# Experts on sorted tokens: 15 register-addressed tiles of 128 rows per slot in place of nine dense passes

## The chip, the cores and the metric

The kernel runs on one core of a Trainium2 chip. The core has a matrix engine (PE, with its weight loads shown apart as PEld), a vector engine (DVE), an activation engine (ACT), a general engine (POOL) and an engine that only issues transfers (SP). They run side by side and hand work to each other by semaphores. The metric is the device time of one launch in microseconds, as the median over several runs. Lower is better.

## What is computed

Two layers over x of shape (8, 512, 128), in float32. Each layer is: layer norm with a modulation, an attention, a residual, layer norm with a modulation, a feed-forward part, a residual. The change touches only the feed-forward part of layer 0, a mixture of experts. Cut to that:

```python
def _ffn(x, gw, uw, dw):
    return jax.nn.silu(x @ gw.T) * (x @ uw.T) @ dw.T
T, E, TOP_K = 4096, 8, 2                    # tokens, experts, experts of one token
shared = _ffn(xf, shared_gate, shared_up, shared_down)      # weights 352 x 128
probs = jax.nn.softmax(xf @ gate_w.T, axis=-1)
topw, topi = jax.lax.top_k(probs, TOP_K)
topw = topw / (topw.sum(-1, keepdims=True) + 1e-20)
comb = zeros((T, E)).at[arange(T)[:, None], topi].add(topw)
routed = sum over e of _ffn(xf, expert_gate[e], expert_up[e], expert_down[e]) * comb[:, e:e+1]
return shared + routed
```

So of the eight experts a token needs two, and the shared one.

## The kernel before

A short first part loads all weights and computes the modulation. Then a loop runs four turns. A turn works on two batch elements of 512 tokens, called slots 0 and 1. Activations lie transposed in SBUF, 128 features on the partitions and 512 tokens along the row (`X`, `Hh`, `G`, `XC`, `SQ`, one of each per slot). A turn is: `attention(0)`, `moe()`, `attention(1)`, two `local_layer`s, and an end in which the next turn's first steps are mixed. Each engine has these functions once, and each runs its own instructions in the order in which they are written. A semaphore wait holds everything behind it on its engine.

`moe()` has 54 units: two slots, nine experts (number 0 is the shared one), and three pieces of the hidden width 352 (`CH` = 128, 128, 96). A unit m is, on PE, a gate product (L873) and an up product (L880) of 512 columns into PSUM banks 0/1 or 2/3 by turns, and then the down product of unit m-1 (L861), which accumulates in bank 4 (slot 0) or 5 (slot 1). ACT takes Silu of the gate bank (L1123), DVE multiplies it with the up bank (L1438). Before each routed expert's three units POOL multiplies the slot's tokens with the expert's routing weights (L1598). These come from `comb` through DRAM, broadcast to 128 partitions by SP (L602). All 512 tokens pass through all nine experts.

Between the units stand small steps on PSUM banks 6 and 7, listed by `schedule` under the unit's number. They are the end of slot 1's attention (`ot`, `ob`, `y`, and the layer norm `lc`, `ls`, `lb`), slot 1's routing (`g` are the logits, L754 on PE and L1343 to L1364 on DVE; `c` turns `comb` around, L758), and the first steps of layer 1 for slot 0 (`lc` ... `hb`). From unit 41 on there are 32 products `a` (L730), three to a unit. They are scores of layer 1's first two head groups, of which DVE takes row maxima (L1311). The function `early` puts them between a unit's own products. Slot 0's `g` and `c` stand inside `attention(0)`, at positions (6, 1) and (7, 0) of its 8 by 4 grid. In attention, a score product is L801 on PE (exponentiated at L1101 on ACT), a score for maxima is L788 on PE (L1397 on DVE), and a product with the values is L817. `attention(1)` on PE starts when slot 1's residual (L1427) is there.

SP's transfers are also in one order: for layer 1 it writes slot 0's query and key parts (L566, six transfers), reads rows of ones (L575), and reads the parts back for four head groups (L586, 16 transfers). `link` on DVE makes an operation wait for the one before.

## Time and profile before

| | us |
|---|---|
| median of 3 runs | 3224.49 |
| lowest and highest | 3206.31 and 3236.93 |
| the profiled execution's own time | 3210.82 |
| its span in the profile | 3209.0 |
| PE busy in the span | 2613.6 (81%) |
| DVE busy | 1806.1 (56%) |
| ACT busy | 1655.5 (52%) |
| POOL busy | 406.1 (13%) |

The profile is one execution. The page gives each engine's busy time, a strip of the span in 40 slices, the chain of work that ended last, and groups of instructions by line. Views of the trace give the instructions in order of time, the busy time of each engine in chosen stretches, and the transfers. A float32 product shows as two pairs of weight load and matmul, so a row "x2" on PE is one such product.

### The profile page before, as it was taken

How to read it: one execution, taken by the hardware profiler on the slowest of the kernel's cores; microseconds unless marked ns; L12 is line 12 of the kernel's file. 1: busy time of each engine (PE TensorE's matmuls, PEld its weight loads, DVE VectorE, ACT ScalarE, POOL GpSimd, SP SyncE). 2: the span in 40 equal slices, each digit the busy share in tenths (PEclk: the TensorE clock that was granted, in tenths of full speed). 3: DMA queues.
4: the chain of work that ended last, by engine and by line, in shares of the span. 5: the costliest groups of instructions: out<-in, count | busy, mean ns of one | idle time of the engine just before them, and what ended most of it. 6: DMA issues, size and time to landing. Idle time of an engine off the chain costs nothing. (4 is left out here: it accounts for less than half of the span.)

```text
span 3209.0 us, 37205 instructions
## 1 busy us (share of the span) xinstructions
PE 2613.6 (81%) x12382; PEld 1126.9 (35%) x12382; DVE 1806.1 (56%) x3953; ACT 1655.5 (52%) x3650; POOL 406.1 (13%) x379
## 2 busy tenths in 40 slices
PE   2789988777688998777868899878787899887777
PEld 1224322445322432253522342235452233224444
DVE  2753575655493358556458236764737624657463
ACT  0452256766364326676626433666753632467574
POOL 0101101221000100213001110030301011003120
PEclk9789988898797998889869899899987889889998
DMA  4200110000110011000011020100002001000000
GB/s 167 59 26 24 51 36 6 1 1 4 52 41 21 24 51 41 1 1 1 4 52 41 24 65 7 41 1 1 1 7 78 20 31 55 25 17 1 1 1 30
DMA packets 67480, 88.86 MB, mean 28 GB/s; under 512 B 10848, under 2 KB 45664, under 8 KB 66848
## 3 DMA queue, kind: packets, MB, share of 16 engines
q1 hardware_dynamic: 67280, 86.36, 8.7%
q8 instruction: 106, 1.74, 0.2%
q14 instruction: 94, 0.77, 0.1%
HBM read 56.57 MB, written 28.97 MB: 27 GB/s over the span
## 5 line engine op out<-in xcount | busy, mean ns | idle before, releaser
L1101 ACT ACTIVATE stage_memory<-banks 128x512 f32<-128x512 f32 x1024 | 543.9, 600 | 412.3 <-PE banks L801 409.1
L1397 DVE TENSOR_REDUCE mx<-banks 128x1 f32<-128x512 f32 x896 | 559.7, 682 | 129.3 <-PE banks L788 127.1
L801 PE MATMUL banks<-stage_memory 51*128 51x512 bf16 x1024 | 357.1, 443 | 48.7 <-ACT stage_memory L1101 42.5
L817 PE MATMUL banks<-stage_memory 128*16 128x512 f32 x2048 | 323.5, 710 | 75.0 <-ACT stage_memory L1115 74.5
L788 PE MATMUL banks<-stage_memory 48*128 48x512 bf16 x896 | 340.2, 462 | 37.8 <-DVE mx L1397 17.3
L1123 ACT ACTIVATE stage_memory<-banks 128x512 f32<-128x512 f32 (+1 forms) x216 | 128.1, 595 | 420.6 <-PE banks L873 420.1
L1438 DVE TENSOR_TENSOR stage_memory<-stage_memory,banks 128x512 f32<-128x512 f32 (+1 forms) x216 | 147.4, 685 | 327.4 <-PE banks L880 321.5
L1564 POOL TENSOR_TENSOR rs<-ve,mhalf 128x4 f32<-128x4 f32 x49 | 49.3, 1007 | 1720.2 <-DVE ve L1265 1720.2
L1194 ACT ACTIVATE stage_memory<-banks,lm,nrm 128x192 f32<-128x192 f32 (+1 forms) x512 | 248.9, 513 | 0.2
L861 PE MATMUL banks<-stage_memory,mw 128*128 128x512 f32 (+1 forms) x432 | 228.6, 611 | 18.1 <-DVE stage_memory L1438 18.1
L873 PE MATMUL banks<-H,mw 128*128 128x512 f32 (+1 forms) x432 | 228.8, 611 | 3.1 <-issue 3.1
L1574 POOL TENSOR_TENSOR stage_memory<-stage_memory,tab 128x512 f32<-128x512 f32 x128 | 162.8, 1272 | 384.4 <-ACT stage_memory L1152 364.1
L880 PE MATMUL banks<-stage_memory,mw 128*128 128x512 f32 (+1 forms) x384 | 201.6, 607 | 0.0
L1508 DVE TENSOR_REDUCE lm<-banks 128x4 f32<-128x768 f32 (+1 forms) x128 | 112.4, 878 | 146.1 <-PE banks L950 145.8
L788 PEld LDWEIGHTS banks<-stage_memory 48*128 48x128 bf16 x896 | 66.3, 98 | 298.8 <-DVE mx L1397 177.0
L919 PE MATMUL banks<-fw,SH 128*128 128x512 f32 x256 | 140.8, 633 | 20.1 <-DVE SH L1389 17.0
L801 PEld LDWEIGHTS banks<-stage_memory 51*128 51x128 bf16 x1024 | 68.6, 98 | 235.6 <-ACT stage_memory L1101 152.3
L1598 POOL TENSOR_TENSOR stage_memory<-H,stage_memory 128x512 f32<-128x512 f32 x64 | 80.7, 1266 | 509.0 <-PE banks L880 350.1
L1464 DVE TENSOR_TENSOR stage_memory<-banks,tab 128x512 f32<-128x512 f32 x128 | 85.2, 666 | 98.6 <-ACT stage_memory L1152 98.2
L768 PE MATMUL banks<-G,fw 128*128 128x512 f32 (+1 forms) x192 | 115.2, 700 | 30.5 <-DVE stage_memory L1374 13.2
L985 PE MATMUL banks<-stage_memory 128*64 128x128 f32 x1024 | 101.3, 298 | 40.2 <-ACT stage_memory L1177 30.8
L950 PE MATMUL banks<-stage_memory 64*128 64x192 f32 (+1 forms) x1024 | 129.0, 377 | 0.0
(193 smaller groups left out, 4198.9 us busy)
## 6 DMA issues: line engine op xcount, KB each, us to landing
stage_memory<-scr_parts SPq DMA_DIRECT2D x256, 96.0 KB, 2.6
stage_memory<-scr_comb SPq DMA_DIRECT2D x64, 256.0 KB, 3.6
scr_parts<-stage_memory SPq DMA_DIRECT2D x34, 384.0 KB, 2.6
scr_parts<-stage_memory SPq DMA_DIRECT2D x34, 256.0 KB, 2.9
mw<-in_moe_w SPq DMA_DIRECT2D x1, 4900.0 KB, 20.9
scr_parts<-stage_memory SPq DMA_DIRECT2D x34, 128.0 KB, 2.8
fw<-in_ffn_w SPq DMA_DIRECT2D x1, 3114.0 KB, 27.1
stage_memory<-m SPq DMA_DIRECT2D x192, 4.0 KB
```

The source lines that it names most:

```text
L788: mm(bank[i % 3][:, :], *score_operands(n, s), start=True, stop=True).then_inc(a_mm, 1)
L801: mm(bank[(3, 4, 6)[v % 3]][:, :], kst[rows_k, n, pair, t * 128:(t + 1) * 128], qst[rows_k, n, pair, :], start=True, stop=True).then_inc(s ...
L817: r = mm(bank[5][32 * hh:32 * hh + 16, :], vaug[u][:, t, GRP * g + hh, :], pt[(v + k) % PTB], start=(t == 0), stop=(t == NT - 1))
L861: mm(bank[4 + u][:, :], MW("d")[0:CH[c], (3 * e + c) * 128:(3 * e + c + 1) * 128], hd[u][m % 2][0:CH[c], :], start=(e == 0 and c == 0), st ...
L873: mm(bank[p][0:CH[c], :], MW("g")[:, w:w + CH[c]], Hh[u][:, :], start=True, stop=True) \
L880: mm(bank[p + 1][0:CH[c], :], MW("u")[:, w:w + CH[c]], src, start=True, stop=True) \
L919: mm(bank[m % 16 % 3][:, :], SH[u][:, t * 128:(t + 1) * 128], FW(n, d), start=True, stop=True).then_inc(f_main, 1)
L1101: fn(pt[v % PTB], bank[(3, 4, 6)[v % 3]][:, :], ACT.Exp, scale=float(DH) ** -0.5) \
L1194: fn(pr[w % 3][:, par, j, 64 + lo:256], bank[2 * (w % 2) + par][:, j * 192 + lo:j * 192 + 192], ACT.Exp, scale=nrm[:, u, 1, t, h:h + 1], b ...
L1397: nc.vector.tensor_reduce(mx[n % 2][:, c:c + 1], bank[i % 3][:, :], axis=AX.X, op=ALU.max).then_inc(a_mx, 1)
L1438: tt(hd[u][m % 2][0:c, :], sl[u][m % 2][0:c, :], bank[2 * (m % 2) + 1][0:c, :], ALU.mult) \
L1574: tt(heads(xt[m % 2]), heads(raw2[m % 2]), tab[:, d, 2 * (n == "k"), t, :].unsqueeze(1).to_broadcast([128, LH, LD]), ALU.mult) \
```

## The change

The routed experts work on sorted tokens. Per slot, the 1024 pairs of a token and a chosen expert are laid out by expert, each expert's part filled up to whole tiles of 128 rows; 15 tiles are always enough (`TILES`), and all 15 are always computed. The shared expert stays dense.

- Routing (DVE step `g`) leaves `chosen` and `sent` in place of `comb`. PE step `c` counts by products with a triangular matrix and a matrix of ones. DVE step `c` makes of it each pair's row number `place_i`, and each tile's expert as a column offset `tile_i`: 14 operations, nearly each of which waits for the one before, the row numbers being ready after the ninth. `c` of slot 0 stands at (6, 3) now.
- PE step `ht` turns the tokens to row form. POOL writes them with 8 indirect transfers of 128 rows of 512 bytes into DRAM (`rows_apart`), SP reads the sorted rows back in 4 transfers (`rows_back`), PE turns them again (`xt`, four tiles to a step, ACT copies).
- A tile is a gate and an up product of 352 columns with the tile's rows stationary and weights at a register's offset moving, then Silu on ACT, the product on DVE, three transposes on PE, a copy on ACT, three down products of 128 columns into bank 5, and a copy on DVE. The unit order is 15 tiles of slot 0, 3 + 3 shared units, 15 tiles of slot 1 (`MOE_ORDER`), 36 units in all. The turns of unit m-1 and the down products of unit m-2 stand behind unit m's gate and up.
- PE reads the offsets into registers, five at a time (`experts_of`): ahead of the first tile of a slot, and behind gate and up of tiles 4 and 9.
- SP writes the tiles' outputs in 3 transfers per slot (`tiles_out`), POOL gathers them back to token order with 8 indirect transfers (`rows_together`), DVE weighs them (`z`), and PE adds and turns them (`co`), from which DVE updates `X`.
- The 32 score products `a` all stand behind the last unit now, with `z` and `co` of slot 1 after the first 28.
- Added once: 10 transfers that zero the sorted buffer (SP, in the first part). Added per turn: a reset of POOL's transfer semaphores. Taken away: POOL's 16 multiplications and SP's 16 broadcasts and 2 writes of `comb`.

```diff
+EW = 2 * HID + 3 * 128
+TILES = 2 * S // 128 + E - 1
+BATCH = 4
+FETCH = 5
+MOE_ORDER = [("tile", 0, k) for k in range(TILES)] + [("shared", u, c) for u in range(SLOTS) for c in range(3)] + \
+    [("tile", 1, k) for k in range(TILES)]
@@ schedule
-    att[0][(6, 1)] = [("g", 0)]
-    att[0][(7, 0)] = [("c", 0)]
-    moe = {k + 1: steps for k, steps in enumerate(way_out(0))}
-    moe.update({10: [("g", 1)], 13: [("c", 1)], 29: [("lc", 2, 0)], 30: [("ls", 2, 0)], 31: [("lb", 2, 0)],
-                32: [("p", 1, 0, 0), ("p", 1, 0, 1), ("hs", 0)], 33: [("v", 1, 0)], 34: [("hr", 0)],
-                35: [("hb", 0, 0), ("hb", 0, 1)]})
-    for k in range(32):
-        moe.setdefault(41 + k // 3, []).append(("a", 1, k // 16, k % 16))
-    moe[53] = [("m", 1, 0)]
+    att[0][(6, 1)] = [("g", 0), ("ht", 0)]
+    att[0][(6, 3)] = [("c", 0)]
+    moe = {k: steps for k, steps in enumerate(way_out(0))}
+    moe[1].append(("xt", 0, 2))
+    moe[3].append(("xt", 0, 3))
+    moe.update({6: [("g", 1)], 7: [("ht", 1)], 9: [("c", 1)], 22: [("z", 0)], 23: [("co", 0)], 24: [("lc", 2, 0)],
+                25: [("ls", 2, 0)], 26: [("lb", 2, 0)], 27: [("p", 1, 0, 0), ("p", 1, 0, 1), ("hs", 0)],
+                28: [("v", 1, 0)], 29: [("hr", 0)], 30: [("hb", 0, 0), ("hb", 0, 1)]})
+    for q in range(4):
+        moe[17 + q] = [("xt", 1, q)]
+    moe[MOE_UNITS + 2] = [("a", 1, k // 16, k % 16) for k in range(32)] + [("m", 1, 0)]
+    first = [("xt", 0, 0), ("xt", 0, 1)]
+    moe[MOE_UNITS + 2][28:28] = [("z", 1), ("co", 1)]
@@ SP
+                    rows_back(0)
+                    for i in range(3):
+                        tiles_out(0, i)
+                    rows_back(1)
+                    for i in range(2):
+                        tiles_out(1, i)
                     attention(1)
...
@@ PE, moe
+                            for i in range(k, k + FETCH):
+                                expert[u, i] = nc.tensor.value_load(tile_i[u][0:1, i:i + 1], min_val=EW, max_val=E * EW)
...
+                            if m >= 2:
+                                pe.wait_ge(mo_hd, m - 1)
+                                if MOE_ORDER[m - 2][0] == "tile":
+                                    pe.wait_ge(mo_ht, tile_count(m - 1))
+                            if kind == "tile":
...
+                                mm(bank[p][:, 0:HID], xgt[u][:, k, :], MW("e")[:, bass.ds(expert[u, k], HID)],
+                                   start=True, stop=True).then_inc(mo_g, 1)
+                                mm(bank[p + 1][:, 0:HID], xgt[u][:, k, :], MW("e")[:, bass.ds(expert[u, k] + HID, HID)],
+                                   start=True, stop=True).then_inc(mo_u, 1)
+                                if k % FETCH == FETCH - 1 and k + 1 < TILES:
+                                    experts_of(u, k + 1)
...
@@ POOL
+                        for t in range(NT):
+                            for j in range(2):
+                                nc.gpsimd.indirect_dma_start(
+                                    scr_x[u], bass.IndirectOffsetOnAxis(place_i[u][:, j * NT + t:j * NT + t + 1], 0),
+                                    htok[u][:, t, :], None).then_inc(rows_out[u], 16)
...
+                        pool.wait_ge(y_out[u], 16 * 3)
+                        for t in range(NT):
+                            for j in range(2):
+                                nc.gpsimd.indirect_dma_start(
+                                    yg[u][:, j, t, :], None,
+                                    scr_y[u], bass.IndirectOffsetOnAxis(place_i[u][:, j * NT + t:j * NT + t + 1], 0)) \
+                                    .then_inc(y_in[u], 16)
```

How the order moves on the engines. First PE, in the middle of `moe()`, before: two units of slot 0 (gate, up, down of the one before) and the routing step `g` of slot 1 (L754).

```order
L873 MATMUL banks<-H0,mw 128x512
L880 MATMUL banks<-stage_memory,mw 128x512
L861 MATMUL banks<-stage_memory,mw 128x512
L754 MATMUL banks<-mw,H1 128x8 x4
L873 MATMUL banks<-H0,mw 96x512
L880 MATMUL banks<-stage_memory,mw 96x512
L861 MATMUL banks<-stage_memory,mw 128x512
```

The same engine after the change, tile 8 of slot 0: each ISA row computes an address, then come gate (L951), up (L953), three transposes of tile 7 (L973) and three down products of tile 6 (L992).

```order
L951 ISA
L951 MATMUL banks<-mw,stage_memory 128x352
L953 ISA
L953 MATMUL banks<-mw,stage_memory 128x352
L973 MATMUL banks<-cst,stage_memory 128x128 x2
L973 MATMUL banks<-cst,stage_memory 96x128
L992 ISA
L992 MATMUL banks<-mw,stage_memory 128x128
L992 ISA
L992 MATMUL banks<-mw,stage_memory 128x128
L992 ISA
L992 MATMUL banks<-mw,stage_memory 128x128
```

A unit of three products of 512 columns became a tile of two of 352, three transposes and three of 128. Behind the up product of tiles 4 and 9 stand the register loads; here those of tile 4, of which two of the five are shown.

```order
L953 ISA
L953 MATMUL banks<-mw,stage_memory 128x352
L936 TENSOR_LOAD G0
L936 ISA x2
L936 TENSOR_LOAD G0
L936 ISA x2
```

The loads are instructions of PE's own queue, and the transposes of the tile before stand behind them. Second, PE near the end of `moe()` before, with the score products (L730) between the units' products.

```order
L873 MATMUL banks<-H1,mw 128x512
L730 MATMUL banks<-stage_memory 128x512
L880 MATMUL banks<-stage_memory,mw 128x512
L730 MATMUL banks<-stage_memory 128x512
L861 MATMUL banks<-stage_memory,mw 128x512
L730 MATMUL banks<-stage_memory 128x512
```

After the change the same place reads as follows: the last tile's down product (L992), 28 score products (L784), `co` of slot 1 (L830), four more scores, and the maxima's transpose.

```order
L992 ISA
L992 MATMUL banks<-mw,stage_memory 128x128
L784 MATMUL banks<-stage_memory 128x512 x28
L830 MATMUL banks<-cst,stage_memory 128x128 x8
L784 MATMUL banks<-stage_memory 128x512 x4
L791 MATMUL banks<-cst,mx0 16x128
```

The scores left the units and stand behind them. Third, SP between the two attentions, after the change: the end of slot 1's rows in (L650), the first two thirds of its tiles out (L657), then layer 1's parts (L615), the ones (L624), the parts back (L635), and only then the last third of slot 1's tiles.

```order
L650 DMA stage_memory<-scr_x1 128x4x128 x3
L650 DMA stage_memory<-scr_x1 128x3x128
L657 DMA scr_y1<-stage_memory 128x5x128 x2
L615 DMA scr_parts<-stage_memory 128x3x512
L615 DMA scr_parts<-stage_memory 128x2x512
L615 DMA scr_parts<-stage_memory 128x512
L615 DMA scr_parts<-stage_memory 128x3x512
L615 DMA scr_parts<-stage_memory 128x2x512
L615 DMA scr_parts<-stage_memory 128x512
L624 DMA stage_memory<-in_ones 3x4096 x2
L635 DMA stage_memory<-scr_parts 48x1024 x16
L657 DMA scr_y1<-stage_memory 128x5x128
```

Slot 1's last tiles out stand behind 24 other transfers, and its rows in (as the diff shows) behind all of slot 0's tiles out.

## Rows read from the trace of the kernel before

**Rows 1.** The page: busy time, share of the span, instructions of each engine
```profile
PE 2613.6 (81%) x12382; PEld 1126.9 (35%) x12382; DVE 1806.1 (56%) x3953; ACT 1655.5 (52%) x3650; POOL 406.1 (13%) x379
```

**Rows 2.** The four moe stages: start:end, length, PE, PEld, DVE, ACT, POOL, clock, DMA
```profile
231.50:406.60 175.10, 169.21 (x441) 69.20 (x441) 75.95 (x142) 49.66 (x79) 22.51 (x20) 1.00 0.13 37
1014.10:1192.60 178.50, 172.57 (x442) 70.52 (x442) 75.92 (x142) 49.67 (x79) 22.53 (x20) 0.98 0.12 36
1798.20:1973.40 175.20, 169.24 (x442) 69.29 (x442) 75.93 (x142) 49.70 (x79) 22.55 (x20) 1.00 0.12 37
2580.50:2759.10 178.60, 172.66 (x441) 70.48 (x441) 75.94 (x142) 49.71 (x79) 22.58 (x20) 0.98 0.12 36
```

**Rows 3.** PE in order of time, in moe: start, duration, line (start to start counts)
```profile
279.16 1.02 PE L873 MATMUL banks<-H,mw 128*128 128x512 f32 x2
...
281.74 1.02 PE L873 MATMUL banks<-H,mw 128*96 128x512 f32 x2
...
318.67 0.95 PE L700 MATMUL banks<-cst,SQ 128*128 128x1 f32 x8
319.48 1.10 PE L873 MATMUL banks<-H,mw 128*128 128x512 f32 x2
...
322.13 0.60 PE L704 MATMUL banks<-cst,rs 128*128 128x128 f32 x4
322.57 1.02 PE L873 MATMUL banks<-H,mw 128*96 128x512 f32 x2
...
331.81 1.06 PE L712 MATMUL banks<-aw,H 128*128 128x128 f32 x8
332.70 1.02 PE L873 MATMUL banks<-H,mw 128*128 128x512 f32 x2
```

**Rows 4.** All engines in order of time, units 41 to 51 with score products
```profile
354.49 1.02 PE L873 MATMUL banks<-H,mw 128*96 128x512 f32 x2
355.44 0.39 PE L730 MATMUL banks<-stage_memory 48*128 48x512 bf16 x1
...
399.14 1.02 PE L873 MATMUL banks<-H,mw 128*128 128x512 f32 x2
```

**Rows 5.** Groups of lines and shapes, 195 to 415 us
```profile
L1311 DVE TENSOR_REDUCE mx<-banks 128x1 f32<-128x512 f32 x32 | 22.0, 688 | 11.5 <-PE banks L730 11.5
L1123 ACT ACTIVATE stage_memory<-banks 128x512 f32<-128x512 f32 x36 | 21.4, 596 | 69.9 <-PE banks L873 69.8
L1598 POOL TENSOR_TENSOR stage_memory<-H,stage_memory 128x512 f32<-128x512 f32 x16 | 20.2, 1266 | 123.4 <-PE banks L880 86.3 <-PE banks L817 37.1
L1123 ACT ACT_TABLE_LOAD x3 | 3.8, 1283 | 0.1
L1427 DVE SCALAR_TENSOR_TENSOR X<-banks,modu,X 128x512 f32<-128x512 f32 x2 | 1.5, 750 | 0.0
```

**Rows 6.** Line 558: SP's register instructions ahead of its loop-addressed transfer
```profile
L558 SPq FUSED_REGOPS  x8: 46/47/55, 78.6 to 3145.9; - x8
```

**Rows 7.** All engines in order of time, end of attention(0)
```profile
204.63 0.18 DVE L1358 RECIPROCAL G<-G 128x4 f32<-128x4 f32 x1
204.84 0.17 DVE L1359 TENSOR_TENSOR G<-G 128x8 f32<-128x8 f32 x1
...
210.54 1.03 PE L801 MATMUL banks<-stage_memory 51*128 51x512 bf16 x3
...
211.83 0.60 PE L801 MATMUL banks<-stage_memory 51*128 51x512 bf16 x1 [0.26 <-ACT stage_memory L1101]
...
215.17 1.01 PE L758 MATMUL banks<-cst,G 128*8 128x128 f32 x4
```

**Rows 8.** Transfers by line: size each, median us from issue to landing
```profile
stage_memory<-scr_parts SPq DMA_DIRECT2D x256, 96.0 KB, 2.6
scr_parts<-stage_memory SPq DMA_DIRECT2D x34, 384.0 KB, 2.6
scr_parts<-stage_memory SPq DMA_DIRECT2D x34, 256.0 KB, 2.9
```

**Rows 9.** Engines' busy time in one stretch at the end of attention(0), columns as in rows 2
```profile
200.00:230.00 30.00, 23.41 (x106) 5.13 (x109) 6.45 (x35) 16.03 (x32) 0.00 (x0) 0.72 0.10 36
```

**Rows 10.** SP's issues and PE in order of time, 338 to 357 us
```profile
338.11 0.60 PE L724 MATMUL banks<-XC,selb 96*128 96x512 bf16 x2
...
342.99 3.85 SPq L566 DMA_DIRECT2D scr_parts<-stage_memory  x6
...
349.08 1.70 SPq L586 DMA_DIRECT2D stage_memory<-scr_parts  x4
```

**Rows 11.** All engines in order of time, the first part
```profile
1.20 0.42 SPq L398 DMA_DIRECT2D stage_memory<-in_cT  x1
...
32.10 0.21 ACT L411 ACTIVATE stage_memory<-stage_memory 128x16 f32<-128x16 f32 x1 [30.08 <-DMA fw<-in_ffn_w]
...
46.93 0.17 DVE L460 TENSOR_SCALAR mod<-mod 128x8 f32<-128x8 f32 x1
```

More of the change, by code:

```diff
@@ L199, in schedule @@
         if l == 0:
-            for m in range(54):
+            order += first
+            for m in range(MOE_UNITS + 3):
                 order += moe.get(m, [])
@@ L228, in schedule @@
         k += 1
-    return start, att, moe, lp, lw, end, where, before
+    return start, att, first, moe, lp, lw, end, where, before
 def adaln_kernel(nc, x, consts, sel, ones, att_w, moe_w, ffn_w, vec, cT, wmod, out):
```

387 lines of the change are left out of this document (260 added, 127 removed).

## The prediction

> **What bounds the kernel now.** I read the busy times first: PE is at 81%, every other engine at 56% or less [rows 1]. Then the stage that changes: the four `moe()` stages take 175.1 to 178.6 us, 707.4 in all, so 176.9 a turn, and PE is busy for nearly all of it at a granted clock of 0.98 to 1.00, which is the 2.4 GHz level, while DVE is busy for 76 us and ACT for 50 [rows 2]. So PE's work is the stage's length, and less of it is worth its full time until a wait takes its place. The unit in PE's order of time: from one gate product to the next is 281.74 - 279.16 = 2.58 us for three products of 512 columns, 0.86 each [rows 3]. Where three score products are mixed into a unit, eleven units take 399.14 - 354.49 = 44.65 us, 16.3 more than 11 x 2.58, so a score costs 0.51 us there [rows 4]. The old stage is then 54 x 2.58 = 139.3, 32 x 0.51 = 16.3, and 21.3 for all steps and waits.
>
> **The new stage, per turn.**
>
> *Tiles.* A product of 352 columns is 0.86 x 352/512 = 0.59. Four float32 transposes take 0.44 before the next product starts (0.11 each), four products of 128 columns 0.89 (0.22 each) [rows 3]. A tile is 2 x 0.59 + 3 x 0.11 + 3 x 0.22 = 2.17 us of PE. The next-but-one gate waits for ACT's copy of the turned tile. That copy is 0.6 us for 512 columns [rows 5], 0.45 for 384, and beside it PE has the 0.66 of down products, so it is just covered. Should that cover fail whole, the tile is 2.8. Five address computations are 46 ns each where SP runs them [rows 6], in PE's queue mostly ahead of the array. I take 2.4. 30 tiles: 72.0; bounds 65 to 84. Six shared units: 15.5. DVE and ACT have about 1 us of work per tile each, so neither becomes the bound.
>
> *Steps.* The 21.3 are carried over. New: eight `xt` of four transposes at 0.43 (3.4), `ht` of slot 1 (0.4), `c` of slot 1 with eight products of few columns at 0.20 (from the 0.81 of four such [rows 3]) for the old 0.4 (1.2), `co` of slot 0 with eight products at 0.22 (1.8). Together 6.8. Their DVE work (14 small operations spaced 0.21 us [rows 7], 3 us) fits into a unit or two of DVE's slack.
>
> *Register loads.* 30 per turn, six batches of five. No row shows one. Below, the register instruction of 46 ns [rows 6]; above, an engine that fetches its own table, 1.28 us [rows 5]. Between them stands a chained DVE operation on a few SBUF numbers, 0.21 us from start to start [rows 7]. A load must read SBUF and come back, and two checks stand behind it, so I take 0.5. A batch is 2.5. The queue of the array covers 1.17 (gate and up) in the four middle batches and 1.7 behind the shared unit: 2.5 + 4 x 1.33 + 0.8 = 8.6. Bounds 0 and 32 (at 1.28: 6.4 + 4 x 5.2 + 4.7). *(The Trainium skill, "Runtime: NRT & Kernel Launch", section "Instruction fetch mechanics", gives about 200 ns per register loaded from outside. By it a middle batch is 1.0 us and hidden, the term nearly 1, and the time some 30 us lower than my sum. No run here shows it yet.)*
>
> *Indirect transfers.* 8 per slot and direction on POOL, in three chains. Let p be the time POOL needs for one. The nearest rows are POOL's own operation over 128 rows, 1.27 [rows 5], and below it a pause of nothing; above, 2.6 if each waited for the landing of the last [rows 8]. I take 1.2. (a) Slot 0's rows out: `c` falls between the score products at 210.5 and 211.8 [rows 7], plus 2 us of products, at a granted clock that averages 0.72 there [rows 9], and nine operations at 0.21 gives 215.4; then 8p, 2.6 landing, 3.0 for the way back: 221.0 + 8p against 231.5, where the stage starts [rows 2]. Free up to p = 1.3. (b) Slot 0's outputs: 3.3 out (0.4 to issue [rows 11], 2.9 to land [rows 8]), 8p, 2.6, against four shared units with an `xt` each (12.0), a batch, and two tiles to unit 22, 17.2 in all. Free up to 1.4. (c) Slot 1's last outputs stand on SP behind 24 transfers. From `hb` on PE to the first part read back are 349.08 - 338.11 = 11.0 us, and three more groups of 1.8 and the last one end at 18.2 [rows 10]; the last tile comes about 15 us after `hb` (five tiles and the drain), so these outputs leave 3.2 late; then 3.3 + 8p + 2.6, against 28 scores at 0.7 = 19.6. Free up to 1.3. At 1.2 all is hidden.
>
> *The end.* The 32 scores lose their cover. A maximum is 0.688 us [rows 5] and two banks alternate, so PE's product and the handovers lie beside it: 0.7 each, 22.4 (bounds 19 to 24). Draining the last tile (Silu, product, turns, copy, down, copy) 3.0. `z` is two rows' length of DVE 0.7 = 1.4, `co` 1.8, the update of X 0.75 [rows 5], handovers 0.3: 4.2.
>
> *Clock and small handovers* where PE idles in a batch or a drain: 4.
>
> Sum: 72.0 + 15.5 + 21.3 + 6.8 + 8.6 + 22.4 + 3.0 + 4.2 + 4 = 157.8, so -19.1. Outside the stage: slot 0's `ht` and heavier `c` in attention(0), about 2, and the reset of semaphores, 1 (bounds 0 and 5). That is -16 a turn, -64 in four. The zeroing transfers once at the start end 10 x 0.42 + 2.9 = 7.1 us after the weights have landed at 32.1; DVE's setup there runs to 46.9 [rows 11], so they cost nothing, or 7 if that cover were gone. What POOL and SP lose (22.5 us of POOL's time a turn [rows 2]) was not on the path: 0.
>
> Against the profiled execution, 3210.8 - 64 = 3147. The median of the runs shown is 13.7 higher, so I forecast 3160, a gain of 2.0%. A measurement of this kernel can tell about 1% from no change.
>
> **Rivals.**
>
> *Register loads as dear as a table fetch.* At 1.28 us the batches cost 32 instead of 8.6, and PE stands for 5 us at a time, with some 2 us more at the 1.2 GHz level: +25 a turn, 3261, slower. For: the next instructions read the register, so loads can't overlap, and `turn` and `down` queue behind them. Against: one word is less than a table. It decides at 30(v - 0.5) = 16, v = 1.03 us.
>
> *Indirect transfers slower than their cover.* Beyond p = 1.33 all three chains grow by 8p each. At 2.0 that eats the 16, so 3224, no change; at 2.6 it is +30 a turn, 3280. For: 128 separate rows each, and nothing in the trace shows a POOL transfer. Against: consecutive transfers don't depend on each other. *(The Trainium skill, "DMA: Bandwidth & Descriptors", section "Anatomy of one DMA — SWDGE (gpsimd) path", puts a fixed 2.0 us on a transfer issued from GpSimd, plus bytes over 436 GB/s; 64 KB would be an estimated 2.15, and if that were paid one after the other the time would be about 3239. It rests on waiting for receipts, which eight in flight could share.)*
>
> *The tile runs at latency, not at PE's work.* With 2.8 a tile the gain loses 12 a turn: 3208, no change. For: cover and copy are equal to 0.2 us. Against: two tiles are in flight.
>
> *Cheap loads and tight tiles.* Loads hidden and 2.2 a tile: another 14 a turn, 3104.
>
> **Chances.** The forecast 0.45, cheap loads and tight tiles 0.12, the tile at latency 0.10, transfers slower than their cover 0.15 (half of it within 1%), dear loads 0.18. So faster by over 1%: 0.57; within 1%: 0.19; slower by over 1%: 0.24. The range reaches from a little below the fast case to the slow ones without their far ends: 3090 to 3275. The forecast's own range is 3120 to 3190.
>
> **What would show it.** Tiles: gate to gate (L951) 2.2 to 2.6 us within a batch. Loads: behind the up product of tiles 4 and 9 a gap of 1.3 us before the transposes (L973); 5 us is the first rival. Transfers: 16 indirect issues of one slot spaced 1.2 us, and no wait of the first `xt`, of `z` or of `co`; a wait there that grows with their spacing is the second. End: DVE's maxima at 0.7, back to back. POOL's multiplications gone and nothing shorter for it. If the stages come out at 158 but the turns don't shorten, attention(1) or the turn's end took it, which would make the forecast wrong in a place that I priced at 3 us.

## The result, and the profile after

| | before | after |
|---|---|---|
| median, us (16 runs each) | 3225.3 | 3201.3 |
| lowest and highest | 3206.3, 3236.9 | 3184.8, 3215.1 |
| the profiled execution's own time | 3210.8 | 3184.8 |
| its span | 3209.0 | 3183.1 |

The ratio is 0.9928, with an interval of 0.9908 to 0.9948: 24 us or 0.7% less, where 64 us or 2.0% were forecast. By the prediction's own bound that is "within 1%", which had a chance of 0.19 (the parts that it names, 0.10 and half of 0.15, make 0.175). The range of 3090 to 3275 holds the time, the forecast's own range of 3120 to 3190 does not. The profiled execution after is the fastest of its 16, 16.5 us under the median; the one before is 14.5 under its own, so the two can be set side by side. Medians here and below are over all executions, while ratios leave out those that ran in a slower state of the chip, which changes the reading of one kernel only, near the end.

The page's busy times, to set beside [rows 1]:

```profile
PE 2495.2 (78%) x13166; PEld 1201.8 (38%) x13166; DVE 1802.6 (57%) x4113; ACT 1670.0 (52%) x3730; POOL 450.1 (14%) x443
```

PE lost 118 us of work in the whole span, and the span only 26. The four `moe()` stages, from the first `xt` to attention(1)'s first product, with the columns of [rows 2]:

```profile
237.70:401.27 163.57, 134.97 (x621) 85.41 (x622) 71.81 (x168) 53.53 (x99) 26.26 (x28) 0.88 0.17 48
1015.70:1181.39 165.69, 139.38 (x622) 87.30 (x622) 72.15 (x168) 53.53 (x99) 26.26 (x28) 0.85 0.17 48
1790.60:1956.53 165.93, 138.32 (x622) 87.21 (x622) 72.24 (x168) 53.53 (x99) 26.27 (x28) 0.86 0.18 48
2568.80:2734.27 165.47, 138.22 (x621) 87.22 (x622) 72.37 (x168) 53.53 (x99) 26.29 (x28) 0.86 0.17 48
```

The mean is 165.2 us. Before it was 176.9, so the stage gives 11.7 a turn where 19.1 were forecast. The clock column is the second reading: 0.98 to 1.00 before, 0.85 to 0.88 now. Part of PE's saved work came back as the same products at 1.2 GHz. The waits of PE in turn 1's stage (engine and line, who is waited for, us in total, times, longest):

```profile
PE banks L951 <- ACT stage_memory L1264: 4.6, 2, 3.7
PE banks L973 <- issue: 3.9, 2, 1.9
PE banks L973 <- DVE stage_memory L1612: 3.5, 3, 1.4
PE banks L951 <- issue: 3.1, 2, 2.8
...
PE banks L830 <- DVE stage_memory L1559: 2.0, 1, 2.0
PE banks L784 <- DMA stage_memory<-scr_parts: 1.8, 1, 1.8
PE banks L825 <- DMA stage_memory<-scr_x: 1.7, 1, 1.7
PE banks L980 <- DVE X L1622: 1.6, 1, 1.6
```

Most of "issue" is the register loads. Two waits name a DMA, which the prediction had priced at nothing, and a wait of 1.6 us, also missing from the prediction, stands at the first shared unit of slot 1. Its down product waits until DVE (L1622) has taken slot 0's shared sum out of bank 4.

The longest single wait, 3.7 us (3.1 to 3.7 in the four turns), has to do with neither loads nor transfers:

```profile
358.30 0.85 PE L951 MATMUL banks<-mw,stage_memory 128*128 x2 [3.69 <-ACT stage_memory L1264]
```

It is the step `hb` of layer 1. From 351.4 to 358.1 DVE and ACT work through it by turns, and in ACT's order the tile's Silu and its copy (L1264) stand behind it. The dense stage had the same stop at 2.8 us (its down product at 345.80), so it came in with the 21.3 us that the prediction carried over. With single register loads it grows to 4.7, and none of the experiments takes it away.

PE in order of time (start, duration, line): a tile with a routing step (L808) behind its products, slot 0's loads behind tile 9, and undisturbed tiles:

```profile
261.99 0.76 PE L951 MATMUL banks<-mw,stage_memory 128*128 x2
...
264.17 0.96 PE L808 MATMUL banks<-mw,H 128*128 128x8 f32 x8
264.99 0.84 PE L951 MATMUL banks<-mw,stage_memory 128*128 x2
...
272.02 0.85 PE L951 MATMUL banks<-mw,stage_memory 128*128 x2
272.72 0.76 PE L953 MATMUL banks<-mw,stage_memory 128*128 x2
275.41 0.55 PE L973 MATMUL banks<-cst,stage_memory 128*128 128x128 f32 x3 [1.94 <-issue]
...
278.47 1.52 PE L951 MATMUL banks<-mw,stage_memory 128*128 x2
279.78 1.38 PE L953 MATMUL banks<-mw,stage_memory 128*128 x2
...
284.88 0.85 PE L951 MATMUL banks<-mw,stage_memory 128*128 x2
...
287.42 0.85 PE L951 MATMUL banks<-mw,stage_memory 128*128 x2
...
289.97 0.85 PE L951 MATMUL banks<-mw,stage_memory 128*128 x2
```

An undisturbed tile takes 2.50 to 2.55 us (forecast 2.4, PE's work 2.17), but only some seven of the thirty are undisturbed. A tile with a step behind it takes the step and 2.18 to 2.28: here 3.00 from gate to gate, of which the step has 0.82 (264.99 - 264.17). Behind up of tile 9 stands a gap of 1.94 (forecast 1.3), and 3 us later a gate and an up product take 1.31 and 1.17 from start to start where they take 0.69 and 0.59 otherwise. One batch of loads, line 936 (durations min/median/max, first and last start):

```profile
L936 PEldq TENSOR_LOAD <-G x5: 293/297/308, 272.2 to 274.8; - x5
L936 PEldq FUSED_REGOPS  x5: 146/146/151, 272.5 to 275.1; - x5
L936 PEldq SEQ_ASSERT  x5: 18/18/18, 272.7 to 275.3; - x5
```

The three durations add to 0.46 us, but five loads start over 2.6 us: 0.65 from one to the next, so 3.3 for a batch and not 2.5. (The Trainium skill, "Runtime: NRT & Kernel Launch", section "Instruction fetch mechanics", has about 200 ns a register for a TENSOR_LOAD, and speaks of loads from HBM. These come from SBUF, and the trace does not agree: 0.30 for the row alone, 0.65 to the next.)

POOL, with durations and landing of the rows out, and their spacing:

```profile
218.71 1.22 POOL L1778 DMA_INDIRECT scr_x<-XC,G  x1 [23.69 <-DVE G L1524]
220.24 0.96 POOL L1778 DMA_INDIRECT scr_x<-XC,G  x1 [0.30 <-issue]
221.50 0.96 POOL L1778 DMA_INDIRECT scr_x<-XC,G  x1 [0.30 <-issue]
...
scr_x<-XC,G POOLq DMA_INDIRECT x64, 2.2
```

1.26 us from one to the next (forecast 1.2). (The 2.0 us of the Trainium skill, "DMA: Bandwidth & Descriptors", section "Anatomy of one DMA — SWDGE (gpsimd) path", fit the 2.2 to landing. Since the transfers start each 1.26, their landing times overlap, and what the prediction feared, that they be paid one after the other, is not so.) SP's queue shows where the two DMA waits come from:

```profile
285.17 14.35 SPq L657 DMA_DIRECT2D scr_y<-stage_memory  x2
299.56 2.45 SPq L650 DMA_DIRECT2D stage_memory<-scr_x  x4
...
361.10 0.36 SPq L657 DMA_DIRECT2D scr_y<-stage_memory  x1
361.50 4.59 SPq L615 DMA_DIRECT2D scr_parts<-stage_memory  x6
```

Slot 1's indirect writes are issued at 291.4 and land 2.2 later, but SP reads the rows back only at 299.56, behind `tiles_out(0, 2)`, which waits for tile 14. And `hb`'s parts, which DVE had finished at 358.05, stand behind `tiles_out(1, 1)`, which waits for slot 1's tile 9, and leave at 361.50.

The end of the stage:

```profile
391.00 1.22 PE L784 MATMUL banks<-stage_memory 48*128 48x512 bf16 x2 [0.17 <-DVE mx L1454]
394.23 3.50 PE L830 MATMUL banks<-cst,stage_memory 128*128 128x128 f32 x16 [2.01 <-DVE stage_memory L1559]
...
400.37 0.28 PE L791 MATMUL banks<-cst,mx 128*16 128x128 f32 x1 [0.21 <-DVE mx L1454]
401.27 0.58 PE L860 MATMUL banks<-stage_memory 48*128 48x512 bf16 x1 [0.63 <-DVE mx L1454]
404.76 0.58 PE L873 MATMUL banks<-stage_memory 51*128 51x512 bf16 x1 [2.90 <-DMA stage_memory<-m]
```

Maxima come each 0.695 us, as forecast. `co` takes 3.5 us at 1.2 GHz (forecast 1.8), and attention(1)'s first exponentiated score (L873) starts 3.5 us after its first product (L860), because it needs the maxima's rows; in the dense kernel that is 1.9 to 2.1.

### The profile page after: what moved, and what is told of

Same layout as the page of the kernel before. It is cut to its first block and busy times, and to the rows that moved or that the text cites. A ratio compares the mean times of both kernels' runs of the same rounds, so it can differ in the third digit from the quotient of the medians.

```text
span 3183.1 us, 40248 instructions
## 1 busy us (share of the span) xinstructions
PE 2495.2 (78%) x13166; PEld 1201.8 (38%) x13166; DVE 1802.6 (57%) x4113; ACT 1670.0 (52%) x3730; POOL 450.1 (14%) x443
## 5 line engine op out<-in xcount | busy, mean ns | idle before, releaser
L1232 ACT ACTIVATE stage_memory<-banks 128x512 f32<-128x512 f32 x1024 | 544.0, 600 | 525.8 <-PE banks L873 522.3
L873 PE MATMUL banks<-stage_memory 51*128 51x512 bf16 x1024 | 357.7, 445 | 52.8 <-ACT stage_memory L1232 41.3
L889 PE MATMUL banks<-stage_memory 128*16 128x512 f32 x2048 | 332.5, 730 | 74.2 <-ACT stage_memory L1246 74.2
L860 PE MATMUL banks<-stage_memory 48*128 48x512 bf16 x896 | 338.4, 459 | 42.9 <-DMA stage_memory<-scr_parts 21.6
L1612 DVE TENSOR_TENSOR stage_memory<-stage_memory,banks 128x352 f32<-128x352 f32 (+1 forms) x144 | 78.9, 548 | 241.3 <-PE banks L953 143.6
L860 PEld LDWEIGHTS banks<-stage_memory 48*128 48x128 bf16 x896 | 66.4, 98 | 301.0 <-DVE mx L1573 177.5
L873 PEld LDWEIGHTS banks<-stage_memory 51*128 51x128 bf16 x1024 | 68.3, 98 | 242.1 <-ACT stage_memory L1232 155.3
L1258 ACT ACTIVATE stage_memory<-banks 128x352 f32<-128x352 f32 (+1 forms) x144 | 69.9, 485 | 150.8 <-PE banks L951 125.1
L951 PE MATMUL banks<-mw,stage_memory 128*128 x240 | 112.3, 554 | 30.8 <-ACT stage_memory L1264 16.8
L1293 ACT ACTIVATE stage_memory<-banks 128x512 f32<-128x512 f32 x128 | 76.0, 594 | 100.4 <-PE banks L1041 100.3
L1088 PE MATMUL banks<-cst,stage_memory 128*128 128x128 f32 x512 | 128.1, 309 | 0.0
L1701 DVE TENSOR_SCALAR stage_memory<-stage_memory,lrec 128x192 f32<-128x192 f32 (+1 forms) x512 | 124.8, 308 | 4.5
```

The costliest lines, as they stand in the source:

```text
L860: mm(bank[i % 3][:, :], *score_operands(n, s), start=True, stop=True).then_inc(a_mm, 1)
L873: mm(bank[(3, 4, 6)[v % 3]][:, :], kst[rows_k, n, pair, t * 128:(t + 1) * 128], qst[rows_k, n, pair, :], start=True, stop=True).then_inc(s ...
L889: r = mm(bank[5][32 * hh:32 * hh + 16, :], vaug[u][:, t, GRP * g + hh, :], pt[(v + k) % PTB], start=(t == 0), stop=(t == NT - 1))
L951: mm(bank[p][:, 0:HID], xgt[u][:, k, :], MW("e")[:, bass.ds(expert[u, k], HID)], start=True, stop=True).then_inc(mo_g, 1)
L1088: r = nc.tensor.transpose(bank[4][:, a:a + 128], pr[w % 3][:, par, j, 128:256], ident)
L1232: fn(pt[v % PTB], bank[(3, 4, 6)[v % 3]][:, :], ACT.Exp, scale=float(DH) ** -0.5) \
```

## Experiments

All were timed beside the kernel before. Ratios are to it, and the changed kernel's is 0.9928. 0.001 is 3.2 us. A difference between two of these kernels is the difference of their ratios.

A median carries the two attention stages too, and these differ from turn to turn. In the profiled executions of the changed kernel and the fourteen kernels made from it, attention(0), the same in all, took between 148.1 and 155.9 us in the 60 turns. So medians that are some 15 us apart can mislead on a small edit, and the `moe()` stage, from the first `xt` to attention(1)'s first product, is read beside them. It is much steadier:

| kernel | stage, mean of four turns | to the changed kernel |
|---|---|---|
| changed | 165.2 (163.6 to 165.9) | |
| no loads; one; three; ten in a row | 149.8; 150.4; 156.2; 195.4 | -15.3; -14.8; -9.0; +30.2 |
| order on SP | 163.3 | -1.8 |
| maxima's rows early | 165.8 | +0.7 |
| turns in bank 4 | 159.3 | -5.9 |
| indirect transfers slowed | 167.3 | +2.1 |
| one load, order on SP | 146.4 | -18.8 |
| one load, order on SP, bank 4 | 144.5 | -20.6 |
| all five edits | 141.9 | -23.3 |
| all five, five loads in a row | 153.8 | -11.3 |
| scores filled | 168.5 | +3.4 |
| all five, scores filled | 145.5 | -19.6 |

### Register loads

Left out (constant column offsets):

```diff
-    expert[u, i] = nc.tensor.value_load(tile_i[u][0:1, i:i + 1], min_val=EW, max_val=E * EW)
+    expert[u, i] = EW * (1 + i % E)
```

> The changed kernel without its register loads: every tile takes a constant column offset (1 + k mod 8 experts), so the products have the same sizes and the outputs are another mixture. The changed kernel stands at 3201 (0.993 of before). Theory: the loads cost what the gaps of its trace show, 2.8 + 1.1 + 1.9 + 0.3 + 1.4 + 1.9 = 9.4 us a turn, and some 2 us more of products at 1.2 GHz right behind a gap, less 1 to 2 that the routing chain of DVE takes over: -10 a turn, 3161 (0.980). Rival: the gaps lie over waits that would stand there anyway (ACT's table load at the first tile, DVE behind the routing step), so only some 4 a turn goes: 3185 (0.988).

Measured 3130.3, ratio 0.9731 (0.9696 to 0.9766): 64 us less, 16 a turn, well over the theory's 10.

One at a time:

```diff
-    for i in range(k, k + FETCH):                     # 5
+    for i in range(k, k + 1):
...
-    if k % FETCH == FETCH - 1 and k + 1 < TILES:
+    if k + 1 < TILES:
```

> The 30 register loads of a turn stay, but one at a time: behind the gate and up products of a tile stands the load for the next one, where the changed kernel has five in a row behind every fifth tile. Leaving all loads out was worth 63 us (16 a turn). Theory: a single load of 0.46 us hides beside the 1.17 us of products queued on the array, and what costs is the five in a row, by their gaps and by the products at 1.2 GHz behind them; what stays is the first load of each slot and 0.1 us a tile of address work: -12 a turn against the changed kernel, 3153 (0.978). Rival: a load stops the engine wherever it stands, 30 x 0.46 = 14 a turn: 3195 to 3201 (0.992 or more).

Measured 3134.2, ratio 0.9720 (0.9700 to 0.9740): 67 us less with every load still there. The loads themselves are all but free (the stage is 150.4 us with them and 149.8 without); five in a row cost 67 us.

Three in a row, the same lines with 3:

> The changed kernel with three register loads in a row behind every third tile, in place of five behind every fifth. A load takes 0.65 us, so three take 2.0, of which 1.17 lie beside queued products: eight gaps of about 0.8 and two at the slots' starts, some 7 us a turn against 9.4. Theory: a gap costs more than its length only where it is long enough to bring products at 1.2 GHz behind it, and 0.8 is not; then the 7.5 us of slowed products a turn go as well: -9 to -10 a turn, 3163 (0.981). Rival: what counts is the sum of the gaps, and the price goes down as 7 to 9.4: -4 a turn, 3185 (0.988).

Measured 3162.1, ratio 0.9806 (0.9762 to 0.9850), as the theory had it. Ten in a row, each load done twice:

> The changed kernel with each register load done twice, so ten in a row where it has five. Leaving the loads out was worth 16 us a turn, of which its trace shows 9.4 as gaps; the rest is taken to be products at 1.2 GHz behind each gap. Theory: the six gaps grow by 2.3 us each, and what lies behind each gap stays as it is: +14 to +15 a turn, 3259 (1.011). Rival: the time at 1.2 GHz grows with the gap, so that each us of gap costs 1.7 as in the first experiment: +23 a turn, 3295 (1.022).

Measured 3310.9, ratio 1.0269 (1.0226 to 1.0312): 27 us a turn, the rival's time and more, but not by its price. I had put 0.46 us on a load; in this trace the gaps grow by 3.3 a batch (to 6.07, 4.32, 5.20, 3.44, 4.65 and 5.36), 20 a turn, so each us of gap cost 1.4 and not 1.7. What goes beyond the gaps is the clock. Turn 2 from the first `xt` to the first score, one row each of the changed kernel, of ten, three and one in a row, and of none:

```profile
1015.70:1152.30 136.60, 116.23 (x573) 80.57 (x574) 49.08 (x132) 53.53 (x99) 18.57 (x20) 0.92 0.15 45
```
```profile
1046.60:1213.30 166.70, 125.25 (x573) 88.98 (x574) 49.10 (x132) 53.79 (x100) 18.55 (x20) 0.86 0.13 37
```
```profile
1013.50:1140.00 126.50, 108.91 (x572) 75.89 (x572) 48.89 (x132) 53.53 (x99) 18.56 (x20) 0.99 0.17 49
```
```profile
1008.30:1130.20 121.90, 107.79 (x573) 76.23 (x574) 48.90 (x132) 53.58 (x99) 18.57 (x20) 0.99 0.17 51
```
```profile
1006.60:1128.20 121.60, 107.36 (x573) 76.56 (x574) 48.77 (x132) 53.52 (x99) 18.56 (x20) 0.97 0.17 51
```

The products are the same in all five. With ten, five, three and one load in a row PE is busy for 125, 116, 109 and 108 us, and the granted clock is 0.86, 0.92, 0.99 and 0.99. So of the 14.7 us that batches of five cost in this stretch, 8.4 are products at 1.2 GHz and 6.3 are idle time (less than the gaps' 9.4, since `hb`'s stop grows from 3.1 to 4.7 without them). With three in a row the loads' gaps are 1.0 us or less, but for the one ahead of the first tile (1.1 to 1.3), and of the loads' gaps only that one has slowed products behind it, in three of the four turns. The other slowed tiles of that kernel stand behind `hb`'s stop of 4.7.

### Order on SP, and the maxima's rows

```diff
-    for i in range(3): tiles_out(0, i)
-    rows_back(1)
-    for i in range(2): tiles_out(1, i)
+    tiles_out(0, 0); tiles_out(0, 1)
+    rows_back(1)
+    tiles_out(0, 2); tiles_out(1, 0)
...
     parts_out(l, 0)
+    tiles_out(1, 1)
```

(the last two lines are at the start of attention(1).)

> SP's order alone: slot 1's sorted rows are read back ahead of slot 0's last tile outputs, and layer 1's parts of slot 0 are written ahead of slot 1's second tile outputs. In the changed kernel the rows' read stands 6 us behind a transfer that waits for tile 14, and the parts' writes 3.4 us behind one that waits for slot 1's tile 9. Theory: PE's waits for the sorted rows (1.7 us) and for the parts (1.2 to 1.8) both go, -3.2 a turn, 3188 (0.989). Rival: the sum of slot 0's shared part on DVE or the last tile's drain is late next, and half of it stays: -1.5 a turn, 3195.

Measured 3185.4, ratio 0.9885 (0.9852 to 0.9919), 14 us less by the ratios, which leave some 13 either way. Both DMA waits are gone from the list of waits, but of their 3.3 us a turn only 1.8 left the stage, which is what the rival had. The rest of the 14 no trace shows: the profiled execution (3186.6) is no shorter than the changed kernel's (3184.8), since its attention(0) took 4.1 us a turn more and its attention(1) 2.9 less.

```diff
-    32 x a, m
+    17 x a, m, 15 x a
```

> The step that turns the maxima of layer 1's first head group and sends them off stands behind the 17th of the 32 score products and not behind the 32nd. In the changed kernel PE waits 3.4 us from its first product of attention(1) to the first one that needs these rows, in each turn. Theory: that wait is a part of the lost gain, since the 54-unit stage hid half of it (1.9 there): it goes to about 0.3, -3 a turn, 3189 (0.989). Rival: DVE is the bound between the scores and attention(1), so its four small operations (1.2 us) only move: -2 a turn or less, 3193 or more.

Measured 3197.2, ratio 0.9928 (0.9896 to 0.9959): nothing that can be told from noise. The wait for the rows is gone in its trace (0.1 for 3.5), and from the first score to the first exponentiated one turn 1 takes 29.3 us where it took 31.6, but attention(0) is longer in three of its four turns. Inconclusive for the kernel, clear for the wait.

### The tile's pace

```diff
-    transpose(bank[2 * (m % 2)][...], hd[...])        # PE, and ACT's copy from there
+    transpose(bank[4][...], hd[...])
...
-    if MOE_ORDER[m - 2][0] == "tile":
-        pe.wait_ge(mo_ht, tile_count(m - 1))
```

(the last two lines are ahead of the gate product of unit m), with waits for bank 4 ahead of the turns and of the first shared unit.

> The three turns of a tile go into bank 4, which is idle while tiles run, and no longer into the tile's own gate bank. So the gate product two tiles on does not wait for ACT's copy of the turned tile. Theory: in the changed kernel a tile takes 2.50 to 2.54 us for 2.17 of PE's work because of that wait; it falls to 2.2 to 2.3 in the some 22 tiles that nothing else holds, -4 to -5 a turn, of which the end of slot 1 gives back 1 (layer 1's parts come back no earlier): 3185 (0.988). Rival: Silu and the product on DVE set the pace (their chain is about 1.9 us behind the gate product), and the tile stays at 2.5: 3201 (0.993).

Measured 3173.7, ratio 0.9854 (0.9821 to 0.9887), 24 us less. Gate products in its trace:

```profile
283.70 0.76 PE L949 MATMUL banks<-mw,stage_memory 128*128 x2
...
285.89 0.76 PE L949 MATMUL banks<-mw,stage_memory 128*128 x2
...
288.07 0.76 PE L949 MATMUL banks<-mw,stage_memory 128*128 x2
```

2.19 an undisturbed tile: PE's own work. What held it at 2.54 was the wait for ACT's copy. That is some 2.5 of the 5.9 us by which the stage is shorter; the rest lies around the batches of loads and was not traced further.

### Indirect transfers, slowed

```diff
     nc.gpsimd.indirect_dma_start(...)
+    if j == 0:
+        rest()                                        # POOL multiplies 128 x 512
```

> The changed kernel with its indirect transfers slowed: behind every second one POOL does a product of 128 x 512 (1.27 us), so eight take 15.6 us and not 10.1. Theory: by the trace of the changed kernel slot 0's rows are back about 4 us before they are needed, slot 1's 6 us before SP asks for them, slot 0's outputs 4 us before their use, and only slot 1's outputs at the end come just in time: +1.7, 0, +1 and +4.9, together +7.5 a turn, 3231 (1.002). Rival: the covers that the prediction worked out (10.4, 11.2 and 10.4 us for eight) were right, and all three chains are late by 4.4 to 5.2: +15 a turn, 3260 (1.011).

Measured 3212.7, ratio 0.9964 (0.9942 to 0.9987), 11 us more, 3 a turn. In the trace two transfers and their pause take 3.52 us, so eight take 14.0 and not 15.6. Of the longer waits only one changed, the one of `co` in slot 1, from 2.0 to 4.4:

```profile
PE banks L831 <- DVE stage_memory L1560: 4.4, 1, 4.4
```

Of the three chains only the last is close. The theory named it, and made its sum more than twice too large, in part because the pause was shorter than it had it.

### Together

Single loads, bank 4 and SP's order:

> Three edits together on the changed kernel: single register loads, turns of a tile in bank 4, and SP's order with slot 1's sorted rows and layer 1's parts ahead of the tile outputs. Alone the second was worth 24 us and the third 14. Theory: they lie in different places and add up, with 12 a turn for the loads: -21 a turn, 3115 (0.967). Rival: what PE gains is taken by the next wait (layer 1's parts come back at a time set by DVE, ACT and SP), so no more than about the largest one stays: 3150 (0.978).

Measured 3119.9, ratio 0.9663 (0.9641 to 0.9684): 85 us less than the changed kernel, where 105 would be the sum of the three. The stages come nearer to adding up: 20.6 us off a turn, where the three alone give 14.8 + 5.9 + 1.8 = 22.5. Single loads and SP's order alone:

> Single register loads and SP's order, with the turns of a tile back in their gate bank. With all three edits it was 3120 (0.966), with single loads alone 3134 (0.972). Theory: SP's order keeps its 14 us, since its two waits (1.8 and 2.1 us a turn in the kernel with single loads) have nothing else behind them, and the turns' bank is what pays no longer, because layer 1's parts come back at the same time: 3120 (0.967). Rival: the other way round, 3134 (0.972).

Measured 3131.1, ratio 0.9732 (0.9683 to 0.9781), by the median no better than single loads, as the rival has it, with 17 us either way. The trace says otherwise. The stage takes 146.3 to 146.5 us in each of its four turns, where single loads alone have 149.8 to 151.1, and both DMA waits (1.8 each) are gone: 4.0 us a turn. The profiled executions differ by 11.6 us (3130.0 and 3141.6), the medians by 3, and attention(1) alone took 127 to 141 us in this execution's turns, a spread in which 4 us a turn can be lost. So the theory holds for SP's order, which is worth 1.8 us a turn beside the batches and 4.0 without them. Its other half does not: the turns' bank still pays 1.9 of the stage (146.4 to 144.5).

All of it, with the steps moved:

```diff
-    22: [("z", 0)], 23: [("co", 0)], 24: [("lc", 2, 0)], ... 30: [("hb", 0, 0), ("hb", 0, 1)]
+    21: [("z", 0)], 22: [("co", 0)], 23: [("lc", 2, 0)], ... 29: [("hb", 0, 0), ("hb", 0, 1)]
-    28 x a, z, co, 4 x a, m                           # slot 1
+    17 x a, m, 11 x a, z, 2 x a, co, 2 x a
```

> The three edits of the run before, and the steps moved: slot 0's weighing and all of layer 1's first steps one unit earlier, the maxima's rows sent behind the 17th score, and slot 1's sum (co) behind two more scores, so that it lies beside DVE's maxima. In the changed kernel PE waits 2.9 us for the maxima's rows and 2.0 for the weighing, and the sum takes 3.5 us. Theory: -5 a turn against the run before, 3095 (0.961). Rival: the scores begin when the parts have come back and DVE bounds them from there, so the earlier steps are worth nothing and only the 2 us of the rows stay: 3107 (0.965).

Measured 3085.0, ratio 0.9568 (0.9546 to 0.9590): 140 us faster than before, 116 faster than the change. And this kernel with its loads five in a row again:

> The kernel with all five edits (3085, 0.957), but with its register loads five in a row again. Theory: the batches cost there what they cost in the changed kernel, +15 to +17 a turn, 3150 (0.977). Rival: without them the next wait (layer 1's parts, the maxima on DVE) was already close behind, so they cost about half: 3115 (0.966).

Measured 3138.0, ratio 0.9732 (0.9688 to 0.9775): +53, 13 a turn, of which 11.9 in the stage (14.8 in the changed kernel). Batches cost there nearly what they cost in the changed kernel, so most of it is their own price and not that of a neighbour.

### The clock in the scores

```diff
+    mm(bank[s % GRP // 2][:, 0:256], q, k[:, 0:256], start=True, stop=True)   # read by nobody
     r = mm(o[:, :], q, k, start=True, stop=True)
```

> The changed kernel with one more product of 256 columns (into an idle bank, read by nobody) ahead of each of the 32 exposed scores. There PE is busy about 60% while DVE takes a maximum each 0.695 us, and its granted clock is 0.51; slot 1's sum behind them takes 3.5 us for 1.95 of the same products at full clock, and attention(1) begins with products of twice their length. Theory: PE falls to 1.2 GHz because it pauses between the scores; kept busy it stays at 2.4 GHz, where score and filler take 0.39 + 0.2, under DVE's 0.695. The sum falls to about 2 us and attention(1) starts fast: -3 a turn, 3189 (0.989). Rival: the pauses aren't the cause and the level stays at 1.2 GHz; then score and filler take 0.6 + 0.3 = 0.9 and PE becomes the bound, +6 a turn: 3225 (1.000).

Measured 3204.8, ratio 0.9939 (0.9911 to 0.9967), not to be told from the changed kernel by the median. By the trace the theory fell and the rival stands. Busy time in the scores, of the changed kernel and of this one:

```profile
373.20:394.20 21.00, 16.45 (x28) 2.71 (x28) 19.29 (x29) 0.00 (x0) 7.71 (x8) 0.51 0.35 84
```
```profile
376.60:396.70 20.10, 18.56 (x52) 3.36 (x52) 16.74 (x26) 0.00 (x0) 7.70 (x8) 0.50 0.34 77
```

PE has hardly a pause left, and stays at the 1.2 GHz level for 20 us. PE is the bound now: two scores and their fillers take 1.60 us from start to start, 0.80 a score where DVE had set 0.695, and the stage is 3.4 us longer, half of the rival's 6. `co` still takes 3.76. The filler is itself a product of 48 rows in bf16, so what another kind of product would do was not tried. In the best kernel:

> The same filler in the kernel with all five edits (3085, 0.957). Theory: -2 to -3 a turn, 3075 (0.954). Rival: +6 a turn, 3109 (0.964).

Measured 3094.6, ratio 0.9602 (0.9558 to 0.9645), 11 us worse at best guess; the intervals overlap, but its stage is 3.7 us a turn longer.

### The steps added to attention(0)

In the kernel before, with what the change adds for PE and ACT at the end of attention(0), first too heavy and then about right:

```diff
-    att[0][(6, 1)] = [("g", 0)]
-    att[0][(7, 0)] = [("c", 0)]
+    att[0][(6, 1)] = [("g", 0), ("ht", 0)]            # ht: four transposes, a copy on ACT
+    att[0][(6, 3)] = [("c", 0)]                       # with 8 products of 32 columns more; then 4 of 8
```

> The kernel before with only what the change adds for PE and ACT to attention(0): slot 0's turn of the tokens to rows with ACT's copy, and its counting step at the earlier place with eight more small products. The prediction priced these at 2 us a turn; in the changed kernel the stretch from attention(0)'s first product to the first tile's turns is 2.7 longer than before. Theory: +2 to +2.7 a turn, 3234 (1.003). Rival: the extra products cost nothing, since attention(0) waits for ACT's exponentials anyway, and the longer stretch is the register loads' and the clock's: 3225 (1.000).

Median 3262.2, ratio 1.0087 (1.0046 to 1.0127). The ratio stands for 28 us, 7 a turn, and it is the one to go by; the next expectation still goes by the 35 of the median.

> The kernel before with slot 0's turn of the tokens to rows (four transposes and ACT's copy) and its counting step at the earlier place with four more products of 8 columns, in attention(0). The heavier stand-in had eight more of 32 columns and cost 35 us, 9 a turn. Theory: what is added here runs at 1.2 GHz and costs twice its 1.3 us at full clock, with nothing beside it: +2.7 a turn, 3237 (1.003). Rival: any added work there moves attention(0) and attention(1) to a lower granted clock (0.78 for 0.83 in the heavier one's trace): +9 a turn, 3262 (1.009).

Measured 3250.0, ratio 1.0096 (1.0066 to 1.0126): 31 us more, 8 a turn, for 1.3 us of work at full clock, and no less than the heavier one. attention(0) of its four turns, from its first exponentiated scores on:

```profile
111.50:242.10 130.60, 111.33 (x576) 29.88 (x575) 81.36 (x177) 75.83 (x145) 8.75 (x10) 0.78 0.11 34
906.90:1027.30 120.40, 101.39 (x575) 27.88 (x574) 81.11 (x177) 75.68 (x145) 8.69 (x10) 0.86 0.11 36
1692.70:1822.30 129.60, 111.33 (x575) 30.10 (x574) 81.50 (x177) 75.76 (x145) 8.68 (x10) 0.78 0.11 34
2496.70:2624.60 127.90, 108.24 (x576) 30.03 (x575) 81.38 (x177) 75.83 (x145) 8.74 (x10) 0.81 0.11 34
```

The same work takes 120.4 us at a mean clock of 0.86 and 130.6 at 0.78. Which it gets differs from turn to turn, and the average is worse with the steps in: from attention(0)'s first product on, 152.0 us for 146.3 before, though its fastest turn (145.3) is as fast as those of before (144.2 to 149.4). The rival holds, without a cause that these runs show.

## Why the prediction was wrong, step by step

By stretch, per turn, as the mean of four (profiled executions):

| | forecast | measured |
|---|---|---|
| `moe()` stage | -19.1 | -11.7 |
| wait for the maxima's rows | 0 | +1.5 |
| attention(0), up to the first `xt` | +2 | +2.7 |
| attention(1) | 0 | +1.6 |
| rest of the turn, with the reset | +1 | -0.7 |
| sum | -16 | -6.6 |

Four times 6.6 is the 26 us between the spans. The direction was right, and so was the place: the stage gives most of it. The size was not, and 7.4 of the missing 9.5 us lie in the stage's sum. No single term carries them. The step that failed most is "at 1.2 all is hidden": transfers and handovers between units stood at nothing in the sum, and PE waits 3.3 us a turn for two transfers. The term for loads and clock is next. Six places together:

- **"At 1.2 all is hidden", 0: 3.3.** The single indirect transfer was priced right (1.26 for 1.2). SP's order wasn't walked. Slot 1's rows in stand in none of the three chains (a) to (c), and their read is 6 us late behind `tiles_out(0, 2)`: PE waits 1.7. In (c) I followed what `hb` delays, not what delays `hb`'s parts: PE waits 1.2 to 1.9 for them. With SP's order changed both waits go, and the stage gives 1.8 of them back beside the batches, 4.0 without.
- **Register loads and clock, "8.6" and "4": 14.6.** The single load is 0.65 us and not 0.5, so a middle gap is 1.94 where the queue holds only gate and up, and not 1.33. The six gaps still add to only 9.4, since ahead of two of them more products were queued (1.1 and 1.4). But long gaps are followed by products at 1.2 GHz, and the whole price is the 136.6 - 122.0 = 14.6 by which single loads shorten the stretch up to the first score. The two terms lacked 2.0. What the prediction did not ask is whether the loads must stand five in a row: that costs 67 us in all, as much as the whole gain that was forecast, and single loads cost next to nothing. *Dear loads*, the first rival, had the mechanism (they can't overlap, `turn` and `down` queue behind, the clock follows), but needed 1.03 us a load and got 0.65.
- **Shared units, "15.5" without a wait: 1.6 more,** slot 1's first down product behind DVE's L1622. No experiment takes it away.
- **The end, "4.2": 5.6** from the start of `z` (392.87) to the 29th maximum (398.44), since `co` runs at 1.2 GHz: 1.4 more.
- **Steps "carried over": 0.6 more,** as `hb`'s stop is 3.4 in the mean for the dense stage's 2.8.
- **The tile, "2.4".** The step "just covered" was wrong where nothing stands between two tiles: ACT's copy is 0.49 us, not 0.45, the handovers lie on top, and it is 2.54. But that is some seven tiles of thirty. Where a step stands behind the tile, PE waits for no copy, and the tile costs 2.18 to 2.28. So the term was not too small in the whole.
- The first five excesses (3.3, 2.0, 1.6, 1.4, 0.6) make 8.9 and the stage is 7.4 over. The other 1.5 went the good way, by the tiles with a step.
- **Scores, "22.4": right,** 28 x 0.695 and four at 0.62.
- **Cover of the chains.** "Free up to 1.3" and "1.4" were wrong for (a) and (b), which have more room: with a mean spacing of 1.76 only (c) shows, by 2.4 us.
- **attention(0), "about 2".** 2.6 in the two profiled executions that the table compares. As the mean of the 60 turns named above it is 151.7 us where the one profiled execution of the kernel before has 146.3, and the same steps in that kernel cost 8 a turn over both attention stages. So "2" was probably too low by several us, through the granted clock and not through the work. The cause, and attention(1)'s 1.6, stay open.
- **Not in the sum at all:** the maxima's rows, sent only behind the last exposed score, 1.5.

The number nearest to the result is that of the third rival, 3208 for a tile at latency. That is chance: it asked for 2.8 us a tile.

## What to carry to other kernels

Where an engine's order holds several short blocking operations, spread them so that each fits beside work already queued: five in a row cost 17 us a turn here, one at a time next to nothing, three in a row less than half. Price a stop of TensorE with the slowed products behind it (here 1.4 us lost for each us of gap that was added), and read the spacing of starts, not the sum of durations. For each transfer said to be free, walk its queue and ask what each transfer ahead of it waits for. When an edit is worth less than the spread of the stages that it leaves alone, judge it by its own stage.

## What the runs showed of the hardware

- A register load on PE's queue takes 0.65 us from start to start (rows of 0.30, 0.146 and 0.018), and does not overlap the next; it does run beside products already queued.
- In the `moe()` stages of the changed kernel, up to the first score, PE's products took up to twice their time (1.53 for 0.76) for 3 to 6 us behind every stop of 1.9 to 2.8 us that the loads made, and behind `hb`'s of 3.1 to 3.7 in three of four turns. Behind stops of 1.6 to 1.7 and shorter they did not. Ahead of the first tile, where PE comes out of attention(0) at a mean clock of 0.77, stops of 1.1 to 1.3 were followed by slowed products in three of four turns of the kernel with three loads in a row.
- PE at 92% busy with bf16 score products of 48 rows stayed at 1.2 GHz for 20 us, while tiles, whose products are float32 with 128 rows, were back at 2.4 GHz after 3 to 6 us at the lower level. Filling its pauses with more of the same did not raise it.
- An indirect transfer of 128 rows of 512 bytes takes POOL 0.96 us, starts each 1.26, and lands after 2.2 (out) or 2.5 (back).
- attention(0), from its first exponentiated scores on, took 120.4 us at a mean granted clock of 0.86 and 130.6 at 0.78, in one execution of one kernel, with DVE and ACT busy for the same time.
